# Attention products with the values issued in pairs of key tiles

## The diff under test

At odd steps the kernel issues the products of the tiles v - 3 and v - 2 one behind the other, at the same place in the step; at even steps it issues none. The tiles 6 and 7 of a unit are thus multiplied at step 1 of the next one. Nothing else differs.

```diff
-                        if v >= 2:
-                            times_values(b, g, v - 2)
-                        elif g > 0:
-                            times_values(b, g - 1, 6 + v)
-                        elif not first:
-                            times_values(b - 1, G - 1, 6 + v)
+                        for w in (v - 3, v - 2) if v % 2 else ():
+                            if w >= 0:
+                                times_values(b, g, w)
+                            elif g > 0:
+                                times_values(b, g - 1, 8 + w)
+                            elif not first:
+                                times_values(b - 1, G - 1, 8 + w)
```

## The computation

```python
q = _heads(x @ Wq + bq); k = _heads(x @ Wk + bk); v = _heads(x @ Wv + bv)
att = jnp.einsum('bhqd,bhkd->bhqk', q, k) * scale
att = jnp.where(causal[None, None], att, -jnp.inf)
y = jnp.einsum('bhqk,bhkd->bhqd', jax.nn.softmax(att, axis=-1), v)
# cross attention: the same without the mask, with keys and values of ctx_512; added to y
# 4 batches, 512 queries and keys, 16 heads of 16 dimensions
```

## The kernel as it stood

| what | value |
|---|---|
| time, median of 3 runs | 855.55 us (854.07 to 858.92) |
| time of the profiled execution | 854.23 us |
| its span | 852.2 us |
| mean granted TensorE clock | 0.983 |
| 190 to 260 us: TensorE, VectorE, ScalarE busy | 68.28, 53.00, 49.70 of 70 us |
| 330 to 400 us: TensorE, VectorE, ScalarE busy | 68.89, 52.82, 48.60 of 70 us |
| 460 to 500 us: TensorE, VectorE, ScalarE busy | 37.19, 10.47, 33.97 of 40 us |
| 560 to 852 us (experts): TensorE busy | 275.52 of 292 us |

### Profiler output for the unedited kernel

How to read it: one execution, slowest core, us unless ns; L and a number is a source line. 1 busy time by engine, 2 the same in 40 slices (tenths; PEclk the granted TensorE clock), 3 DMA queues, 4 the chain that set the end, 5 groups by cost and what they waited for, 6 DMA issues and landing times. The chain is left out here.

```text
span 852.2 us, 13620 instructions
## 1 busy us (share of the span) xinstructions
PE 790.0 (93%) x4108; PEld 407.0 (48%) x4109; DVE 443.1 (52%) x653; ACT 408.6 (48%) x847; POOL 235.3 (28%) x269
## 2 busy tenths in 40 slices
PE   1988979999999999999999989999899999999993
PEld 0544442333343433434353336656566666665662
DVE  4567876777768776887767113553222222222220
ACT  1342426777767666667767862222233333333331
POOL 5563441211113120221212220056222222222222
PEclk9998998999999998999999999999999999999998
DMA  8277376332323434223340105885223233222221
GB/s 239 96 188 215 121 187 164 96 86 71 83 53 94 121 96 101 60 71 89 89 101 3 58 1 173 283 277 190 89 35 48 44 43 47 46 43 45 48 43 18
DMA packets 62448, 84.23 MB, mean 99 GB/s; under 512 B 8512, under 2 KB 49216, under 8 KB 62400
## 3 DMA queue, kind: packets, MB, share of 16 engines
q1 hardware_dynamic: 51712, 70.23, 29.7%
q0 software_dynamic: 7152, 9.34, 6.8%
q10 hardware_dynamic: 3536, 4.08, 1.6%
HBM read 51.96 MB, written 31.66 MB: 98 GB/s over the span
## 5 line engine op out<-in xcount | busy, mean ns | idle before, releaser
L713 DVE TENSOR_REDUCE maxes<-ps 128x2 f32<-128x1024 f32 (+3 forms) x256 | 255.4, 1022 | 93.1 <-PE ps L1164 60.7
L541 ACT ACTIVATE arena<-ps 128x512 f32<-128x512 f32 (+3 forms) x512 | 252.0, 520 | 107.8 <-PE ps L1176 92.6
L1317 PE MATMUL ps<-arena 128*128 (+1 forms) x440 | 206.8, 593 | 0.0
L1176 PE MATMUL ps<-arena 98*128 98x512 bf16 (+3 forms) x512 | 171.2, 350 | 14.1 <-ACT arena L541 6.9
L1161 PE MATMUL ps<-arena 96*128 96x512 bf16 (+3 forms) x512 | 142.7, 349 | 3.5 <-DVE maxes L713 2.3
L1176 PEld LDWEIGHTS ps<-arena 98*128 98x128 bf16 x512 | 48.5, 98 | 158.5 <-ACT arena L541 131.5
L873 DVE SCALAR_TENSOR_TENSOR arena<-arena,ps 128x512 f32<-128x512 f32 x55 | 37.8, 687 | 161.2 <-ACT arena L606 161.2
L1190 PE MATMUL ps<-arena 128*32 128x512 f32 (+3 forms) x1024 | 116.1, 525 | 2.6 <-issue 1.2
L1070 POOL DMA_INDIRECT out<-arena x39 | 60.6, 1553 | 179.8 <-ACT arena L617 176.8
L1317 PEld LDWEIGHTS ps<-arena 128*128 128x128 f32 x440 | 78.4, 190 | 57.0 <-issue 54.1
L1331 PE MATMUL ps<-arena 128*128 (+1 forms) x440 | 104.2, 380 | 0.8 <-ACT arena L611 0.8
(11 more groups left out here) (132 smaller groups left out, 641.1 us busy)
## 6 DMA issues: line engine op xcount, KB each, us to landing
stacks<-arena SPq DMA_DIRECT2D x32, 384.0 KB, 2.6
arena<-stacks SPq DMA_DIRECT2D x64, 192.0 KB, 3.5
arena<-in_We SPq DMA_DIRECT2D x24, 512.0 KB, 5.6
arena<-stacks SPq DMA_DIRECT2D x64, 128.0 KB, 3.5
arena<-routed_rows SPq DMA_DIRECT2D x39, 129.0 KB, 2.1
arena<-stacks SPq DMA_DIRECT2D x64, 64.0 KB, 3.7
routed_rows<-pad SPq DMA_DIRECT2D x9, 387.0 KB, 4.6
xall<-in_x SPq DMA_DIRECT2D x4, 512.0 KB, 9.0
```

The source lines that it names most:

```text
L541: act.activation(prob[:, v % 4, h, q0:SEQ], ps[:, b_bank(b, g, h)[0], q0:SEQ], ACT.Exp, scale=SCALE).then_inc(exp_done, 1)
L713: dve.tensor_reduce(maxes[:, r, y, 2 * pair:2 * pair + 2, qt], ps[:, slot:slot + 2, 0:keys], AX, ALU.max).then_inc(a_maxed, 1)
L1176: pe.matmul(ps[:, bank, q0:SEQ], stk[0:STACKED, g, 2 * y + 1, h, P * j:P * j + P], stk[0:STACKED, g, 2 * y, h, q0:SEQ], start=True, stop=T ...
L1317: mm = pe.matmul(ps[:, 1 + 2 * m + r % 2], xT[:, r % 2, k], w13[:, e, m, k], start=k == 0, stop=k == KT - 1)
```

## On the chip

The kernel now needs 1.6% more time.

The kernel with paired products took 869.73 us (median of 4 runs, 867.35 to 873.93) against 857.23 us before (4 runs, 854.07 to 858.94): 1.0155 times as long, 95% interval 1.0101 to 1.0209, so 12.5 us slower. Its profiled execution has a span of 865.4 us against 852.2 us.

The account below looks back on a forecast made before the run. The prediction took a loop of TensorE and ScalarE to bound attention steps: pairing's 13 us saving is gone in waits, and 0.2 us lost on each of 56 pairs makes it 11 us slower, 866 us, 855 to 878 in 8 of 10.

Parts of the forecast that it names:

- main step: In attention, a pair leaves ScalarE idle about 1.6 us, and six of eight exponentials must then run before the next pair.
- the sum: Over the 56 pairs of the 14 units with score units, 0.2 us lost each, 11 us slower.
- The saving: Around attention products, 0.1 us entry and 0.14 us exit paid once per pair: 0.24 us, 13 us over 56 pairs.
- The main mechanism: Only two score banks are filled ahead while a pair holds TensorE about 1.85 us; ScalarE idles about 1.6 us.
- The consumer: In attention, ScalarE's exponentials, 0.54 to 0.6 us each, are what TensorE's key scores wait for.
- The size in a plain unit: In causal steps, TensorE waits in the step without a product: 0.2 to 0.4 us lost per pair.
- the chain: Two attention steps: 0.3 us to the pair, 1.85 us pair, 0.43 us latency, 3.3 to 3.6 us exponentials: 5.9 to 6.2 us.
- Side work as a filler: In attention, transposes and projections fill TensorE's gaps, so its own work sets the end in most steps.
- way to the other side: TensorE's own work sets most attention steps; most of 13 us returns, about 846 us; faster by over 0.5%: 0.14.
- The last two units: The last two attention units, with four banks, stay as they are: no change in time.

## Afterwards

### Why the forecast of 866 us came out

The forecast was 866 us, slower; 869.73 us was measured, inside its range of 855 to 878 us. Its main step held, but the sum was put together from terms of which several were off.

- **The saving.** It was put at 0.24 us per pair, for the entry into and the exit from a product in four strips of 32 rows. Measured: two single products hold TensorE for 0.99 us each up to the next key score, a pair for 1.86 us, and the 0.1 us of entry falls away once: 0.22 us. The Trainium skill, TensorEngine Tiling (Array Packing), section Key Properties, says that changing the tiling mode drains the engine; the trace agrees in so far as a product by itself holds TensorE for 0.99 us behind 0.1 us of entry, and one right behind another in the same strips adds 0.87 us. Not all of the saving reached the unit even where nothing held it up: with exponentials and maxima both over half their columns, a plain unit of four pairs was 0.38 to 0.54 us shorter than with single products, and not 0.88 us.
- **The main mechanism: the pair starves a consumer with two buffers, and the saving is spent on waiting.** This held, and it is the main cause. ScalarE sat idle 1.58 us after a pair, where 1.6 us had been forecast, then ran its eight exponentials without a gap, and TensorE waited in the step without a product. With exponentials and maxima over half their columns the paired kernel took 828.45 us and the one with single products 829.79 us: the loss of 12.5 us was gone.
- **The consumer.** The forecast named ScalarE alone. That was incomplete. With the exponentials alone over half their columns the pair was still 10.6 us slower (848.94 against 838.32 us), with the maxima alone 10.2 us (857.99 against 847.83 us). Outside the turn of the loop over batches and at like clock, the attention units were 8.1 us slower with pairs as the kernel stands, 4.6 us with short exponentials, 6.4 us with short maxima, and 1.8 us faster with both. VectorE has two slots just as ScalarE has two banks; relieve one, and the other still makes TensorE wait.
- **The size in a plain unit.** Forecast: 0.2 to 0.4 us lost per pair, 0.2 us in the sum, so 0.8 us per unit, mostly in the causal steps. Measured: 23.19 against 23.07 us, 0.12 us per unit. The place was wrong too. The forecast had 5.9 to 6.2 us for two cross steps against 6.1 us before, twice one step of 3.05 us; steps 3 to 5 took 6.02 us after 5.90 us, so the chain held there, but steps 1 to 3 took 5.74 us after 6.01 us and steps 7 to 1 5.63 us after 5.28 us. These last two do not hold the same products before and after: 256 columns moved from the one to the other, as an estimate 0.43 us. With that set off, steps 1 to 3 lost 0.16 us and steps 3 to 5 0.12 us, while steps 5 to 7 (5.80 us after 5.88 us) and 7 to 1, the narrow causal ones where the loss had been forecast, gained 0.08 us each.
- **Side work as a filler.** The forecast's way to the other side had transposes and projections fill the gaps and bring the saving back. The traces show the reverse. The gaps had been filled before the change: a transpose and its copy lengthened steps 3 to 5 by 0.06 us then and by 0.47 us in the paired kernel, where the 0.58 us copy on ScalarE, and VectorE's 1.8 us of statistics in the second unit, stand among the work that TensorE waits for. Units with side work lost 0.2 to 1.4 us each, 5.4 us in all, the largest share of the loss.
- **The last two units were to stay as they are.** They took 1.57 us more (34.16 against 32.59 us): even with four banks ScalarE's idle time for key scores there grew from 2.7 to 5.2 us. With the exponentials alone over half their columns the difference was gone (30.40 against 30.66 us), so ScalarE carried it.
- **Not forecast at all:** the turn of the loop over batches, where TensorE sat idle 3.02 us in place of 1.76 us. With the unit behind it, it took 2.15 us more.

So that 866 us came within 3.7 us of the measured 869.73 us is in part luck: the plain units were charged too much (0.8 us per unit against 0.12 us, some 9.5 us if all 14 units are counted as plain), and side work, the last units and the loop turn, charged with nothing, made up for it. Of the 13.2 us by which the profiled executions differ, 3.71 us lie behind the last product, and how much of that belongs to the change stays open. That stretch took 351.4 to 352.8 us in the four traced kernels with a lower clock in its first 40 us and 348.0 to 350.4 us in the four without; two of each four had pairs, so the traces give no sign that pairing caused it. Why the turn of the loop costs more with pairs stays open too: TensorE's idle time there stayed 0.8 us longer with both consumers relieved, and it was not tried by itself.

### What to carry to other kernels

Before batching a producer's work to save its switches, compare how long the batch holds the producer with how much work its consumers have buffered. Here two buffers held about 1.1 us of exponentials and the pair lasted 1.86 us, so ScalarE idled, and in the next step TensorE waited; as an estimate, the 0.22 us saved per pair came back as some 0.25 us of waiting in plain units (0.12 us net over four pairs) and as more where side work stands. In this kernel the even spread of the long products among the short ones acted as a buffer and also hid side work on the other engines, which surfaced when the spread was lost. Where two consumers stand side by side with the same depth, relieving one shows only a part of the loss (3.5 and 1.7 us here, 9.9 us for both): relieve both together before ruling either out. And before two stretches are compared across a change of order, check that they hold the same work.

### What the runs showed of the hardware

- A product of 512 columns in four strips right behind another in the same strips adds 0.87 us: a pair takes 1.86 us up to the next key score, one alone 0.99 us.
- The schedule is very repeatable. The three plain units took 23.06, 23.07 and 23.07 us before and 23.18, 23.19 and 23.19 us after, so a change of 0.1 us per unit is read from one trace, while the runs of one kernel spread over 5 us and more. The spread comes with the granted clock: in the runs of the paired kernel the mean was 0.982 at 867.35 us and 0.973 at 873.93 us.
- The turn of the loop over batches left TensorE idle for 1.76 us before and 3.02 us after; in both, matmuls soon behind it ran at half pace (two in 1.06 us, where two take 0.60 us in the rows elsewhere), the lower of the clock's two levels, 1.2 in place of 2.4 GHz. In these two executions that unit had a granted clock of 0.90 and 0.88, every other unit from the second on at least 0.98. Over all eight kernels traced, TensorE's idle time there was 1.47 to 3.08 us, and that unit had 0.88 to 0.93 in seven of them; it had 1.00 in the one with the shortest idle time, 1.47 us (single products, short exponentials).
